# Softplus in a Mamba-style kernel: the last correction moves from VectorE to ScalarE and GpSimd

## What was changed

VectorE's correction (w-1)-e is taken out. ScalarE's softplus piece is cut in two; the second part stands two slots later, makes w = 1+e and ln(1+e), and then 1-w. GpSimd adds ln+relu, then e, then 1-w: three additions in place of an addition and a subtraction. The semaphore log_made is now raised by the last ScalarE operation. In the first four softplus tiles VectorE does the three additions.

```diff
+LATE = 6
 LAGS = {
-    "act": {"": (4, {"conv_bwd": 2, "norm_x1": 2, "x_t": 2, "conv_fwd": 2, "z": 2})},
+    "act": {"": (4, {"conv_bwd": 2, "norm_x1": 2, "x_t": 2, "conv_fwd": 2, "z": 2}), "late": (LATE, {})},
     "dve": {"stats": (0, {}), "": (2, {"gate": 0, "up_proj": 0, "dt_fwd": 4, "dt_bwd": 4})},
-    "pool": {"sum": (6, {}), "dt": (8, {}), "": (10, {})},
+    "pool": {"sum": (6, {}), "more": (8, {}), "dt": (8, {}), "": (10, {})},
 }
...
+            elif part == "more":
+
+                eng.wait_ge(softplus_summed, made)
+                eng.tensor_tensor(sp_log[:, :], sp_log[:, :], sp_e[:, :], ALU.add).then_inc(softplus_more, 1)
             elif part == "dt":
 
-                eng.wait_ge(softplus_summed, made)
-                eng.wait_ge(correction_made, made)
+                eng.wait_ge(softplus_more, made)
 
                 wait(eng, decay_made, row.count(SLOTS, -SLOTS + SLOTS // 2 * (r + 1) - J + arg + 1))
-                eng.tensor_tensor(dt[:, r, arg, :], sp_log[:, :], sp_w[:, :], ALU.subtract).then_inc(dt_made, 1)
+                eng.tensor_tensor(dt[:, r, arg, :], sp_log[:, :], sp_w[:, :], ALU.add).then_inc(dt_made, 1)
...
                     act.activation(sp_e[:, :], sp_e[:, :], ACT.Exp, scale=-1.0).then_inc(exp_made, 1)
+                elif name in ("dt_fwd", "dt_bwd"):
+                    use_table("exp")
+                    made = row.count(2 * J, J * int(name == "dt_bwd") + arg + 1)
                     act.wait_ge(exp_made, made)
                     act.activation(sp_w[:, :], sp_e[:, :], ACT.Copy, bias=1.0).then_inc(one_plus_made, 1)
-                    act.activation(sp_log[:, :], sp_e[:, :], ACT.Ln, bias=1.0).then_inc(log_made, 1)
+                    act.activation(sp_log[:, :], sp_e[:, :], ACT.Ln, bias=1.0)
+                    act.wait_ge(one_plus_made, made)
+                    act.activation(sp_w[:, :], sp_w[:, :], ACT.Copy, scale=-1.0, bias=1.0).then_inc(log_made, 1)
...
                 elif name in ("dt_fwd", "dt_bwd"):
                     r = int(name == "dt_bwd")
-                    made = row.count(2 * J, J * r + arg + 1)
-
-                    dve.wait_ge(one_plus_made, made)
-                    dve.scalar_tensor_tensor(out=sp_w[:, :], in0=sp_w[:, :], scalar=1.0, in1=sp_e[:, :], op0=ALU.subtract, op1=ALU.subtract
-                                             ).then_inc(correction_made, 1)
                     if row.first() and r == 0:
-                        for step in ("sum", "dt", ""):
+                        for step in ("sum", "more", "dt", ""):
                             softplus(dve, row, name, arg, step)
```

More of the change, by code:

```diff
@@ L335, in build @@
         bank_emptied = [sem(f"bank_emptied{k}") for k in range(2)]
-        correction_made, exp_made, log_made, one_plus_made = map(sem, ("correction_made", "exp_made", "log_made", "one_plus_made"))
-        softplus_summed, dt_made, dtx_made = map(sem, ("softplus_summed", "dt_made", "dtx_made"))
+        exp_made, log_made, one_plus_made = map(sem, ("exp_made", "log_made", "one_plus_made"))
+        softplus_summed, softplus_more, dt_made, dtx_made = map(sem, ("softplus_summed", "softplus_more", "dt_made", "dtx_made"))
         gated = sem("gated")
@@ L570, in piece @@
                     act.activation(acc[:, row.parity, arg, :], BANK(f), ACT.Copy).then_inc(done, 1)
-                elif name in ("dt_fwd", "dt_bwd"):
+                elif name in ("dt_fwd", "dt_bwd") and part != "late":
                     r = int(name == "dt_bwd")
```

## The program it belongs to

```python
def _branch(x_in, z, conv_w, conv_b, xp_w, dt_w, dt_b, A_log, Dp):
    xc = _causal_conv_silu(x_in, conv_w, conv_b)
    proj = xc @ xp_w.T
    dt, Bm, Cm = jnp.split(proj, [DT_RANK, DT_RANK + D_STATE], axis=-1)
    dt = jax.nn.softplus(dt @ dt_w.T + dt_b)
    return _ssm_scan(xc, dt, -jnp.exp(A_log), Bm, Cm, Dp, z)

def step(h, inp):
    dA = jnp.exp(dt_t[:, :, None] * A[None])
    h = dA * h + (dt_t * x_t)[:, :, None] * B_t[:, None, :]
    y = jnp.einsum('bdn,bn->bd', h, C_t) + D * x_t
```

## The kernel as it stood

| what | value |
|---|---|
| median of 3 runs | 2239.13 us (2238.47 to 2245.37) |
| the profiled execution | 2241.17 us, span 2238.9 us |
| VectorE (DVE) busy | 2114.1 us, 94% |
| ScalarE (ACT) busy | 1238.5 us, 55% |
| GpSimd (POOL) busy | 1437.1 us, 64% |
| TensorE (PE) busy | 1670.5 us, 75% |

### Its profile

The page is one execution under the profiler, slowest core; times in us unless marked ns, Lnnn a source line. Parts: engine busy times, 40 slices in busy tenths (PEclk is TensorE's granted clock), DMA queues, the critical chain, the costliest instruction groups (busy, mean ns, idle before and its releaser), DMA issues. The chain is left out here.

```text
span 2238.9 us, 26218 instructions
## 1 busy us (share of the span) xinstructions
PE 1670.5 (75%) x6976; PEld 1029.6 (46%) x6976; DVE 2114.1 (94%) x2239; ACT 1238.5 (55%) x1908; POOL 1437.1 (64%) x701
## 2 busy tenths in 40 slices
PE   7668667787777877778777777777877787777557
PEld 2344454353544445444454545435454444545444
DVE  4999999999999999999999998999999999999983
ACT  3656745547555574645756465463756547564321
POOL 0676865767667676666857677576775757667640
PEclk9979868989878998799888898898998889888558
DMA  3101110111111111011110111111111011101100
GB/s 113 48 27 36 34 55 30 29 43 34 53 33 34 38 44 45 27 35 43 42 40 29 42 35 40 43 29 43 37 50 34 25 44 37 43 30 35 41 19 10
DMA packets 55600, 86.72 MB, mean 39 GB/s; under 512 B 7954, under 2 KB 21522, under 8 KB 55444
## 3 DMA queue, kind: packets, MB, share of 16 engines
q1 hardware_dynamic: 55444, 84.92, 12.8%
HBM read 80.18 MB, written 4.72 MB: 38 GB/s over the span
## 5 line engine op out<-in xcount | busy, mean ns | idle before, releaser
L484 POOL TENSOR_TENSOR drive<-dtx,b_wide 128x1024 f32<-128x1024 f32 x512 | 1216.0, 2375 | 684.9 <-DVE h L748 619.8
L748 DVE TENSOR_TENSOR_SCAN h<-decay,drive 128x1024 f32<-128x1024 f32 x512 | 1165.7, 2277 | 15.3 <-issue 9.9
L518 ACT ACTIVATE decay<-dt,a_neg 128x511 f32<-128x511 f32 x1024 | 662.8, 680 | 709.6 <-DVE h L748 702.5
L612 PE MATMUL h_t<-ident,h 128*128 128x128 f32 x4096 | 696.2, 310 | 417.3 <-DVE acc L772 389.0
L612 PEld LDWEIGHTS h_t<-ident,h 128*128 128x128 f32 x4096 | 522.8, 158 | 787.6 <-DVE acc L772 484.0
L772 DVE SCALAR_TENSOR_TENSOR acc<-h_t,c_nat,acc 128x512 f32<-128x512 f32 x1020 | 705.0, 730 | 11.9 <-PE h_t L612 11.5
L650 PE MATMUL banks<-x_in,conv_diag 128*128 128x512 f32 x512 | 257.8, 625 | 12.5 <-ACT xc L555 9.9
L650 PEld LDWEIGHTS banks<-x_in,conv_diag 128*128 128x128 f32 x512 | 93.8, 202 | 97.5 <-issue 77.9
L650 PE MATMUL banks<-normed_t,w_gate 128*128 128x512 f32 x192 | 110.4, 695 | 21.6 <-ACT sp_e L580 20.8
L650 PE MATMUL banks<-w_down,hidden 128*128 128x256 f32 x384 | 112.3, 448 | 16.8 <-DVE hidden L871 12.9
L650 PE MATMUL banks<-normed_t,w_up 128*128 128x512 f32 x192 | 106.6, 679 | 15.2 <-ACT hidden L598 15.2
(11 more groups left out here) (82 smaller groups left out, 1236.3 us busy)
## 6 DMA issues: line engine op xcount, KB each, us to landing
b_wide<-b_rows SPq DMA_DIRECT2D x256, 256.0 KB, 3.1
x<-in_u SPq DMA_DIRECT2D x16, 512.0 KB, 4.8
out<-x SPq DMA_DIRECT2D x16, 256.0 KB, 2.3
w_in<-in_in_proj_w SPq DMA_DIRECT2D x1, 1024.0 KB, 5.9
acc<-in_w_gate SPq DMA_DIRECT2D x1, 768.0 KB, 5.8
acc<-in_w_up SPq DMA_DIRECT2D x1, 768.0 KB, 8.0
hidden<-in_w_down SPq DMA_DIRECT2D x1, 768.0 KB, 9.6
w_out<-in_out_proj_w SPq DMA_DIRECT2D x1, 512.0 KB
```

The costliest lines, as they stand in the source:

```text
L484: pool.tensor_tensor(drive[:, at:at + 2, :], dtx[:, r, j:j + 2, :], b_wide[:, step % RING, :].unsqueeze(1).broadcast_to([P, 2, L]), ALU.mu ...
L518: act.activation(decay[:, slot % RING, lo:lo + L - 1], dt[:, r, j, lo:lo + L - 1], ACT.Exp, scale=a_neg[:, r, j, n:n + 1]).then_inc(decay_ ...
L612: last = pe.transpose(h_t[:, number % 2, j * P:(j + 1) * P], h[:, step % 2, j, t * P:(t + 1) * P], ident[:, :])
L748: dve.tensor_tensor_scan(pair(h[:, step % 2], j), pair(decay, bank), pair(drive, bank), 0.0, ALU.mult, ALU.add).then_inc(scan_made, 2)
```

## Expected

The prediction took VectorE to bound the kernel: 2239 us less 89 us of loop corrections, plus 12 us of new waits and 5 us of start-up, gives 2167 us, stated as 2169 us. Range 2150 to 2205 us.

## On the chip

Change in run time: +1.7%.

The changed kernel took 2278.03 us (median of 4 runs, 2276.59 to 2280.09) against 2239.70 us for the kernel before: a ratio of 1.0171, with a 95% interval of 1.0151 to 1.0191. It is slower by 38 us where 70 us less was forecast.

What follows compares the result with a forecast made beforehand.

Steps and rivals of the forecast that it cites:

- VectorE sets the pace: Whole kernel: VectorE is busy for 94% of the span and hardly waits, so loop work taken from it shortens the kernel.
- The removed corrections are worth 89 us: VectorE in the loop: the 60 corrections there take 89 us, 1.49 us each, with no VectorE work replacing them.
- New waits cost 1.5 us a row, 12 us: Loop: where GpSimd slots run long or a later dt holds back ScalarE's next softplus, new waits add 12 us.
- GpSimd's load of 4.9 us: GpSimd slot in the loop: drive at 2.36 us plus two softplus parts at 1.26 us each.
- a ring that gives 5 us: Drive buffers: a drive may end about 5 us after the scan that frees its buffers, against 2.36 us needed.
- GpSimd's addition and ScalarE's copy are nearly hidden: Loop softplus: GpSimd gains 1.26 us and ScalarE 0.63 us per softplus, yet all new loop waits come to only 12 us.
- The start-up loses 5 us: Serial start: each softplus gains about 0.6 us of ScalarE and 0.7 us of VectorE, 5 us for four.
- The sum: Whole kernel: 2239 - 89 + 12 + 5 = 2167 us, though 2169 us was stated.
- The strongest way to the other side: Dense softplus stretches: GpSimd and ScalarE fall behind, 113 us added reaches the scans, about 2268 us; chance of slower 0.07.

## Afterwards

### Why the prediction was wrong

The main cause: ScalarE's second softplus part was put two slots later, into the very slot in which GpSimd makes its first addition of that tile. GpSimd, which had waited 0 us there, waited 90 us in all, with the drive for the next scans behind it in its list; and the dt it made late held back the next softplus and the decay tiles on ScalarE. With that part moved back and every operation of the change kept, the kernel took 2219.1 us against 2278.0 us, and so was 1% faster than before (2240.4 us) where the change was 1.7% slower. 53 of these 59 us come from the forward tiles: with the second part moved back for them alone it took 2225.1 us.

That the split costs this is shown by those runs. The way it takes, through the blocked list of GpSimd, is read from the waits: GpSimd's wait fell from 90.0 to 1.1 us and ScalarE's wait for dt from 100.6 to 62.3 us when the part was moved back. A kernel with GpSimd's first addition put two slots later as well was not run; it would tell the blocked list from what the move does to ScalarE's own slots, where the late part can meet a convolution.

Point by point:

- *VectorE sets the pace.* Right for the kernel before: 15.3 us of waiting before 512 scans. After the change it no longer held in the second half of each row, where the scans wait for decay and drive: six of these halves took 855 us in place of 805.
- *The removed corrections are worth 89 us.* Too much. With the corrections taken out and nothing in their place the kernel gained 64 us. VectorE's busy time fell by 82.0 us (2114.1 to 2032.1), but the scan's waiting rose from 15.3 to 30.1 us, and the layer norm of x from 18.3 to 24.0 us.
- *New waits cost 1.5 us a row, 12 us.* This is the step that failed. The scan's waiting alone rose by 81 us, and VectorE's whole idle time by 98 us. The sum had 12 us of waits and 5 us of start-up for everything that was put in; the runs give 102 us (2176.0 us with the removal alone, 2278.0 us with all of it). I looked at single pairs of slots: GpSimd's load of 4.9 us against a ring that gives 5 us. I did not follow the hand-overs from engine to engine, and I gave the split no price at all; it cost 43.5 us with nothing added and 59 us with the added work in place. ScalarE's part and GpSimd's addition now carry the same lag, 6, and both engines are released by the same scan; ScalarE then makes two decay tiles and three operations, and where a convolution's table load and activation are in front of them, GpSimd stands still for up to 4.6 us.
- *GpSimd's addition and ScalarE's copy are nearly hidden.* No. Without the split the two cost 43 us on top of the removal alone (2176.0 to 2219.1 us), 0.7 us a tile of the 1.9 us that they take. With the split the addition cost 45 us. Letting ScalarE reuse two buffers one addition earlier gave 25 of them back (2252.8 us), so about half comes from the single set of softplus buffers.
- *The start-up loses 5 us.* Close: the reset before the first scan moved from 60.4 to 64.3 us, 3.9 us.
- *The sum.* Its terms give 2167 us; the 2 us between that and the 2169 us forecast have no term. Beside a miss of 109 us they don't matter.
- *Left out:* VectorE's layer norm of x, which shares its stretch with GpSimd's additions, grew by 19.8 us (18.3 to 38.1 us) in the changed kernel. With GpSimd's additional addition left out it stood at 29.9 us. It is not what made the change slow: with the second part moved back for the forward tiles alone it stood at 39.0 us, and the kernel took 2225.1 us.

The strongest way to the other side named the right place, dense stretches in which both engines fall behind, and its 2268 us came near, by luck. But its price was the sum of the added work, 113 us, and that isn't what happened: the same 113 us of work, without the split, ended faster than before.

### What to carry to other kernels

When a producer's operation is moved later in a static order, look up where its consumer stands in its own list, and what stands behind the consumer: a wait at the head of an in-order engine delays everything behind it, here the drive that fed the bottleneck. Work taken from the bottleneck is worth its time only as long as the suppliers keep their lead, so follow one whole cycle, from one tile's buffers to the next, in the stretch where tiles are closest, and not one slot. And a buffer should be released behind its own last reader: that alone gave 25 us here.

### What the runs showed of the hardware

Two kinds of VectorE operation, the normalisation of x and the old correction, took longer beside GpSimd. Four normalisations of 128x256 took 1.38 us together at the start, where GpSimd does nothing. In a row of the kernel before, beside one GpSimd instruction, they took about 2.4 us; beside two, with the removal alone, 3.36 us; beside three, with GpSimd's additional addition left out, 4.36 us; and beside four, in the changed kernel, up to 5.94 us. So each GpSimd instruction that they met cost VectorE one microsecond or more. The changed kernel's timeline, in the start-up and in a row:

```profile
6.68 1.38 DVE L813 TENSOR_SCALAR x<-x,mean_var_in,rstd_in 128x256 f32<-128x256 f32 x4 [0.60 <-ACT rstd_in L536]
...
1228.84 1.39 DVE L800 BATCH_NORM_STATS2 stats<-x 128x6 f32<-128x256 f32 x4
1229.22 2.35 POOL L488 TENSOR_TENSOR drive<-dtx,b_wide 128x1024 f32<-128x1024 f32 x1
...
1234.41 1.28 POOL L364 TENSOR_TENSOR sp_log<-sp_log,sp_relu 128x512 f32<-128x512 f32 x1 [1.60 <-ACT sp_w L594]
1234.87 5.94 DVE L813 TENSOR_SCALAR x<-x,mean_var_in,rstd_in 128x256 f32<-128x256 f32 x4
...
1235.65 2.39 POOL L488 TENSOR_TENSOR drive<-dtx,b_wide 128x1024 f32<-128x1024 f32 x1
...
1238.00 1.32 POOL L368 TENSOR_TENSOR sp_log<-sp_log,sp_e 128x512 f32<-128x512 f32 x1
1239.40 1.26 POOL L374 TENSOR_TENSOR dt<-sp_log,sp_w 128x512 f32<-128x512 f32 x1
1240.73 2.28 DVE L757 TENSOR_TENSOR_SCAN h<-decay,drive 128x1024 f32<-128x1024 f32 x1
```

The four lie against four GpSimd instructions in a row and end just behind the last of them. Not every operation on SBUF is held up: the batch statistics of x, four of 128x256, take 1.39 us beside a drive (1228.84) and 1.41 us in the start-up. The scan, which reads decay from PSUM and drive from SBUF, takes 2.29 us beside two additions (at 1362.20 in the forward stretch above) and 2.28 us here with none.

The Trainium skill, SBUF — State Buffer, section "Who interferes with whom", says that a VectorE operation in a two-port mode, which tensor_scalar can enter, contends with GpSimd for a shared pair of ports, and that whoever issues first has the pair for the whole instruction; and that a VectorE operation with two SBUF inputs contends with a GpSimd instruction that reads SBUF. The trace agrees in its times: 0.35 us a normalisation alone (1.38 / 4), 1.48 us here (5.94 / 4), and 1.84 against 0.68 us for the old correction, which has two SBUF inputs. In which mode the normalisation ran no run shows. So work moved from VectorE to GpSimd came back in part as time of VectorE: GpSimd's additional addition alone took the normalisation from 29.9 to 38.1 us.

An addition of 128x512 took 1.27 us on GpSimd and 0.69 us on VectorE, a factor of 1.8. The Trainium skill, GPSIMD Engine Reference, section "Key points", puts VectorE at about twice GpSimd's speed for elementwise work, with which this agrees.
